# A recommender tower's start: MLP loads ahead of layer 1's filter, which two queues load; dense sums on two engines; the first maps' rests by tiles

**Trace summary.** The page is one execution under the profiler, slowest core; times in us unless marked ns, Lnnn a source line. Parts: engine busy times, 40 slices in busy tenths (PEclk is TensorE's granted clock), DMA queues, the critical chain, the costliest instruction groups (busy, mean ns, idle before and its releaser), DMA issues.

```text
span 1768.3 us, 34526 instructions
## 1 busy us (share of the span) xinstructions
PE 1717.1 (97%) x6911; PEld 1286.7 (73%) x6911; DVE 1493.7 (84%) x4779; ACT 1297.6 (73%) x4579; POOL 1431.4 (81%) x791
## 2 busy tenths in 40 slices
PE   0899999999999999999999999999999999999999
PEld 0577777777777777777777777777777777777774
DVE  2688898898888888889888888888888988888883
ACT  2477787777777778778777777777877777777774
POOL 7488888888888888888888888888888886776764
PEclk9999999999999999999999999999999999999999
DMA  4212211221221221222122122122122212212200
GB/s 101 84 47 76 79 59 62 79 73 48 80 80 44 77 79 49 72 79 65 56 80 77 44 80 79 44 77 79 52 68 80 65 55 77 77 40 76 77 1 0
DMA packets 87282, 115.79 MB, mean 65 GB/s; under 512 B 15752, under 2 KB 37576, under 8 KB 87257
## 3 DMA queue, kind: packets, MB, share of 16 engines
q1 hardware_dynamic: 78777, 110.80, 19.7%
q0 software_dynamic: 8192, 4.21, 1.4%
q10 hardware_dynamic: 288, 0.52, 0.1%
HBM read 107.22 MB, written 8.26 MB: 65 GB/s over the span
## 4 chain that ended last, share of the span: by engine, by line
PE 97%; SPq 2%; DMA 0%; DVE 0%; issue 0%; ACT 0%
PE inner L801 27%; PE inner L803 27%; PE inner L802 27%; PE maps_sum L746 12%; SPq L241 1%; PE maps_sum L741 1%; PE inner L864 1%; PE inner L783 1%; PE inner L857 0%; PE inner L852 0%; PE maps_sum L730 0%; SPq L246 0%; DMA dense_in<-in_dense_ctx 0%; SPq L255 0%; PE inner L793 0%
## 5 line engine op out<-in xcount | busy, mean ns | idle before, releaser
L498 ACT ACTIVATE scaled<-inner,fields 128x128 f32<-128x128 f32 x4096 | 1113.9, 383 | 350.1 <-PE inner L803 326.5
L670 DVE SCALAR_TENSOR_TENSOR scaled<-inner,fields,scaled 128x128 f32<-128x128 f32 x4096 | 1131.5, 342 | 195.4 <-PE inner L803 144.2
L373 POOL TENSOR_TENSOR scaled<-scaled 128x2048 f32<-128x2048 f32 (+2 forms) x384 | 1081.6, 2817 | 233.0 <-DVE scaled L670 207.1
L801 PE MATMUL inner<-filter_high,maps_low 128*128 128x512 f32 x2048 | 864.6, 422 | 1.4 <-DVE maps_low L623 1.4
L803 PE MATMUL inner<-filter_high,maps_high 128*128 128x512 f32 x2048 | 808.4, 395 | 0.0
L802 PE MATMUL inner<-filter_low,maps_high 128*128 128x512 f32 x2048 | 807.1, 394 | 0.0
L801 PEld LDWEIGHTS inner<-filter_high,maps_low 128*128 128x128 f32 x2048 | 385.7, 188 | 126.7 <-issue 25.5
L802 PEld LDWEIGHTS inner<-filter_low,maps_high 128*128 128x128 f32 x2048 | 386.4, 189 | 109.4 <-issue 30.1
L803 PEld LDWEIGHTS inner<-filter_high,maps_high 128*128 128x128 f32 x2048 | 385.4, 188 | 90.5
L359 POOL DMA_INDIRECT embedded<-in_tbl,ids_all x256 | 244.6, 956 | 69.7 <-issue 48.5
L746 PE MATMUL maps_sum<-pairs,filter_sum 128*128 128x512 f32 x512 | 240.4, 592 | 0.0
(11 more groups left out here) (75 smaller groups left out, 309.2 us busy)
## 6 DMA issues: line engine op xcount, KB each, us to landing
pairs<-wrapped_fields SPq DMA_DIRECT2D x313, 256.0 KB, 4.4
repeated<-wrapped_fields SPq DMA_DIRECT2D x63, 256.0 KB, 2.9
wrapped_fields<-early_t SPq DMA_DIRECT2D x126, 64.0 KB
embedded<-in_tbl,ids_all POOLq DMA_INDIRECT x256
top<-in_W_top SPq DMA_DIRECT2D x2, 256.0 KB, 2.9
top<-in_W_top SPq DMA_DIRECT2D x1, 512.0 KB, 4.5
pairs<-wrapped_fields ACTq DMA_DIRECT2D x2, 256.0 KB, 4.9
ids_all<-in_ids SPq DMA_DIRECT2D x1, 112.0 KB, 2.3
```

What stands on the lines that cost most here:

```text
L373: nc.gpsimd.tensor_tensor(tiles[:, :, 0:width], tiles[:, :, 0:width], tiles[:, :, width:2 * width], ALU.add).then_inc(folded, 1)
L498: last = nc.scalar.activation(scaled[:, duo, a, at:at + MAPS], s_banks[a][:, c * MAPS:(c + 1) * MAPS], ACT.Copy, scale=fields[:, par, j, i ...
L670: nc.vector.scalar_tensor_tensor(out=acc, in0=v_banks[step % 2 * 2 + a][:, c * MAPS:(c + 1) * MAPS], scalar=fields[:, par, duo * 2 + a, h: ...
L801: nc.tensor.matmul(y[:, :], low, filter1_high[:, cols], start=True, stop=False)
```

**Old kernel.**

| what | value |
|---|---|
| time, median of 3 runs | 1769.7 us (1769.18 to 1769.96) |
| the profiled execution's own time, and its span | 1770.05 us, 1768.3 us |
| PE (TensorE matmuls) busy | 1717.1 us (97%) |
| DVE (VectorE) busy | 1493.7 us (84%) |
| POOL (GpSimd) busy | 1431.4 us (81%) |
| ACT (ScalarE) busy | 1297.6 us (73%) |
| share of the chain that ended last: PE, SyncE's queue | 97%, 2% |

**Computes.**

```python
e = jnp.stack([tbl_f[ids[:, f]] for f in range(32)], axis=1)      # 1024 x 32 fields x 32 wide
x0 = prev = e
for W in (filter_0, filter_1):                                     # each W of shape (1, fields*maps before, maps)
    z = jnp.einsum('bhd,bmd->bhmd', x0, prev).reshape(b, h * m, d)
    cur = relu(jnp.einsum('bpd,pn->bnd', z, W[0]))
    prev = cur; outs.append(cur)
z = jnp.sum(jnp.concatenate(outs, axis=1), axis=-1)                # 1024 x 256
h = jnp.concatenate([z, dense_ctx], axis=1)                        # 1024 x 272
h = jnp.maximum(h @ W_top1 + b_top1, 0.0)                          # 272 x 512
h = jnp.maximum(h @ W_top2 + b_top2, 0.0)                          # 512 x 256
y = h @ W_top3                                                     # 256 x 1
```

**Modification.** It does five things. SyncE issues the MLP's eight loads, which stood behind layer 1's filter, ahead of it. Layer 1's filter is loaded by two queues: ScalarE issues the distances 1 to 7 (14 loads) ahead of its copies of layer 2's filter, SyncE the distances 8 to 15 and the ends (23 loads). The eight sums of the dense stage with the bias, all on VectorE before, go to VectorE and ScalarE in turn. The signal for the dense stage comes one gather earlier, and ScalarE copies the fields twice before it takes the second group's. The first group's maps' rests are made in two pieces, the first tile's and the others', and the first fill waits for the first piece alone.

```diff
-DENSE_WANTED = 23
+DENSE_WANTED = 22
...
+        PAIRS_BY_ACT = range(1, FIELDS // 4)
+
-        def load_pairs(queue):
+        def load_pairs(queue, distances, ends):
...
-            diagonal = bass.AP(tensor=filter0.tensor, offset=0, ap=[[(FIELDS + 1) * MAPS, FIELDS], [1, MAPS]])
-            queue.dma_start(pair_both[0:(FIELDS - 1) * DIST + 1:DIST, 0, 0, :], diagonal).then_inc(filter0_loaded, 16)
-            for s in range(1, half):
+            for s in distances:
                 at = s % DIST
                 load(s // DIST, at, FIELDS - s, s, (FIELDS - 1) * s)
                 i = FIELDS - s
                 load(s // DIST, at + i * DIST, s, (FIELDS + 1) * i + FIELDS * (s - FIELDS), (FIELDS - 1) * (FIELDS - s))
+            if not ends:
+                return
+            diagonal = bass.AP(tensor=filter0.tensor, offset=0, ap=[[(FIELDS + 1) * MAPS, FIELDS], [1, MAPS]])
+            queue.dma_start(pair_both[0:(FIELDS - 1) * DIST + 1:DIST, 0, 0, :], diagonal).then_inc(filter0_loaded, 16)
...
         def _(sp):
-            sp.wait_ge(blanks_ready, 2)
-            load_pairs(sp)
             sp.wait_ge(blanks_ready, 4)
             for k in range(2):
                 sp.dma_start(top1[:, k, :], w_top1[k * P:(k + 1) * P, :]).then_inc(top_loaded, 16)
...
             sp.dma_start(dense_in[:, :, 0:DENSE],
                          dense.rearrange("(t p) f -> p t f", p=P)).then_inc(top_loaded, 16)
+            load_pairs(sp, range(FIELDS // 4, FIELDS // 2), True)
...
         def _(act):
+            act.wait_ge(blanks_ready, 2)
+            load_pairs(act, PAIRS_BY_ACT, False)
             act.wait_ge(filter1_loaded, 16)
...
+            for n, (half, o) in enumerate(dense_steps):
+                if n % 2 == 0:
+                    continue
+                act.wait_ge(dense_summed, n + 1)
+                nc.scalar.activation(dense_hidden[o][:, half * 512:(half + 1) * 512], inner[n % RING][:, :],
+                                     ACT.Identity, bias=bias1[:, o:o + 1]).then_inc(dense_by_act, 1)
             early_can_be_taken(1)
+            nc.scalar.activation(twice[:, :, 0:FIELDS], rows_of(0), ACT.Copy).then_inc(twice_ready, 1)
             act.wait_ge(dense_wanted, 1)
             take_early(1)
-            nc.scalar.activation(twice[:, :, 0:FIELDS], rows_of(0), ACT.Copy).then_inc(twice_ready, 1)
...
         # VectorE, take_dense
                 for n, (half, o) in enumerate(dense_steps):
+                    if n % 2:
+                        continue
                     dve.wait_ge(dense_summed, n + 1)
...
-            def split_maps(G, par):
+            def split_maps(G, par, cols=slice(0, COLS), ready=maps_low_ready):
                 dve.wait_ge(maps_high_ready, G + 1)
-                nc.vector.scalar_tensor_tensor(out=maps_low[:, par, :], in0=maps_sum[:, :], scalar=0.0,
-                                               in1=maps_high[:, par, :].bitcast(fp32), op0=ALU.max,
-                                               op1=ALU.subtract).then_inc(maps_low_ready, 1)
+                nc.vector.scalar_tensor_tensor(out=maps_low[:, par, cols], in0=maps_sum[:, cols], scalar=0.0,
+                                               in1=maps_high[:, par, cols].bitcast(fp32), op0=ALU.max,
+                                               op1=ALU.subtract).then_inc(ready, 1)
...
             last_low(0, 0)
-            split_maps(0, 0)
+            split_maps(0, 0, slice(0, P), first_low_ready)
+            split_maps(0, 0, slice(P, COLS))
...
         # TensorE, contract_dense, turn_first and group
                     if n >= RING:
-                        pe.wait_ge(dense_ready, n - RING + 1)
+                        pe.wait_ge((dense_ready, dense_by_act)[n % 2], (n - RING) // 2 + 1)
...
-                pe.wait_ge(dense_ready, DENSE_STEPS)
+                pe.wait_ge(dense_ready, DENSE_STEPS // 2)
+                pe.wait_ge(dense_by_act, DENSE_STEPS // 2)
...
-                pe.wait_ge(maps_low_ready, G + 1)
+                pe.wait_ge(maps_low_ready if positive(G) else first_low_ready, G + 1)
...
+                        if not positive(G * STEPS + step) and a:
+                            pe.wait_ge(maps_low_ready, 1)
```

More of the change, by code:

```diff
@@ L206, in dlrm_tower @@
         maps_low_ready = sem("maps_low_ready")
+        first_low_ready = sem("first_low_ready")
         pooled0_added = sem("pooled0_added")
@@ L221, in dlrm_tower @@
         dense_ready = sem("dense_ready")
+        dense_by_act = sem("dense_by_act")
         twice_ready = sem("twice_ready")
```

**Predicted.** TensorE bounds the loop, so only an earlier first fill saves time: rows at 45.25 + 0.65 for copies + 8.9 to the fill, less 0.3, gives 54.5 us, a gain of 12.9 us: 1757.0 us, within 1754.5 to 1764.0.

**After the run.** Faster: a run takes 0.51% less time than it did.

The changed kernel took 1760.83 us (median of 5 runs, 1760.05 to 1761.13) against 1769.7 us: a ratio of 0.9949, 95% interval 0.9935 to 0.9964. It is faster by 8.9 us, where 12.7 us were forecast.

The account below looks back on a forecast made before the run.

Parts of the forecast that it names:

- the start of the first fill: Before TensorE's loop: the change acts only through when its first fill starts, 67.42 us before; savings there reappear at the end.
- GpSimd's signal: Start of the dense stage: the signal, one gather earlier, starts it at about 31.4 us; it ends at about 44.7 us.
- the landing of all filter loads: Loads before the dense stage: with both queues issuing at about 0.8 us a load, all has landed at about 31 us.
- the term of the sum for SyncE's issues: Loads before the dense stage: about 0.8 us per issue, filter split 14 to 23, all landed at about 31 us.
- the 54.5 us forecast: Start of TensorE's fills: 45.25 + 0.65 + 8.9 = 54.8 us, less 0.3 us, a gain of 12.9 us.
- the landing of the first batch tile's rows: Gathers before the first fill: rows there at 45.25 us at the latest, after the dense stage's 44.7 us, so the limit.
- The rival: Filter loads: two queues share one pace, last issue near 40.5 us, VectorE waits; gain about 4 us, 1766 us; no chance given.
- Slower gathers: Gathers beside crowded loads: 1.25 to 1.8 us each, 32 rows near 63 us, about 1775 us; chance of slower 0.02.
- the dense stage's sums on two engines: Dense stage: sharing the sums gives little, since the matmuls set the stage's length of 13.3 us.
- The rests of the first group's maps in two pieces: Just before the first fill: making the first maps' rests by tiles takes 0.3 us off, 54.8 to 54.5 us.

**Why the prediction was right in its direction and in its range, and four microseconds too low.**

The main cause of the gain is that layer 1's filter is loaded by two queues. SyncE's issues, about 0.8 us each, were the chain that the start waited on; ScalarE issues 14 of them beside it, from 1.2 to 12.9 us. With the split alone taken back, so that SyncE issues all filter loads behind the MLP's, the kernel took 1769.9 us against 1760.8 us with it: the whole gain is gone. The first matmul of layer 2 (the first fill) then started at 66.25 us instead of 58.15 us. With the split kept and the MLP's loads put back behind the filter, the kernel took 1758.5 us, and the first fill started at 55.28 us. So the new order of the loads, with the split, costs about 2.9 us at the first fill and 2.3 us in time. Without the split, the new order and the three small changes (the sums on two engines, the earlier signal, the rests in pieces) together are worth nothing in time (1769.9 us against 1770.0 us for the kernel before on the same chip); they were not tried one by one there.

Point by point:

- The forecast held that the change acts through the start of the first fill alone, and that what is saved there is saved at the end: right. The first fill moved by 9.3 us (67.42 to 58.15 us), the time by 8.9 us; behind the first fill the span is 1700.9 us before and 1701.0 us after.
- The forecast started the dense stage (the dense input's share of the MLP's first layer) at about 31.4 us by GpSimd's signal: right for its first part, TensorE's transposes (31.63 us). It was wrong for what follows. The forecast put the landing of all filter loads at about 31 us, with both queues issuing at 0.8 us a load; the last landed at 36.7 us. VectorE waits for it ahead of copying the transposes, so TensorE, done with them, stood 5.3 us, and the 16 dense matmuls ran from 38.92 us instead of about 34 us. This is the step that failed: the term of the sum for SyncE's issues was too small by 5.7 us, and so VectorE's wait for the filter, which the forecast let cost nothing, set the start.
- What made that term too small: the forecast had SyncE issue the MLP's loads ahead at the pace they had behind the filter, without which the 31 us do not come out. In front, SyncE's issues up to the first filter load took about 6.0 us longer than that (an estimate from the pace before): the first MLP issue, behind the 2 MB of layer 2's filter, 6.1 us, where the filter issue in the same place had taken 5.4 us; the other seven 5.9 us, where they had taken 3.6 us; and the first filter issue behind them 3.75 us, against 0.7 to 0.9 us each for those that follow. The DMA engines were full there: a busy share of 1.08 at 292 GB/s from 10 to 15 us (0.49 and 114 GB/s before). Of the 6.0 us, 3.0 us were gone when ScalarE issued no loads; the other 3.0 us stayed, and come with the MLP's loads in front. Full DMA engines alone are not shown to be the reason, since ScalarE's issues in the same stretch kept their pace of 0.83 us; whether the bytes or the many short pieces of the loads ahead count stays open.
- That this wait separates the forecast from the measurement: with VectorE's sum of the filter's halves moved behind the dense stage, and every load as late as in the changed kernel, the dense matmuls ran from 34.28 us, the first fill came at 53.24 us, and the kernel took 1756.6 us. So the wait cost 4.9 us at the first fill and 4.2 us in time, a little more than the 3.8 us by which the forecast was too low. Without it the first fill comes 1.3 us ahead of the 54.5 us forecast; that the time then matches the 1757.0 us so closely is in part luck.
- The forecast made the landing of the first batch tile's rows the limit, at 45.25 us: wrong for the change as made. In the kernel with all dense sums on VectorE, ScalarE was free to take the rows and did so at 43.86 us; in the changed kernel it came to them at 49.17 us, behind its last dense sum. With VectorE's wait for the filter gone the last dense sum ended at 44.27 us, so there the rows and the dense stage come out about level.
- The rival, that two queues share one pace and the gain is 4 us: wrong as a whole, since ScalarE's 14 issues took 11.6 us, the same 0.8 us each. It has a true part, the 3.0 us above, and it named the wait that came: VectorE at the filter ahead of the dense copies. Slower gathers, by which the kernel would have become slower, did not come: their pace stayed 1.25 us.
- That the dense stage's sums on two engines give little: right, no gain is seen. With all on VectorE one run took 1761.0 us; its first fill came at 57.51 us, 0.64 us earlier, of which 0.48 us are an earlier end of the last sum.
- The rests of the first group's maps in two pieces were to save 0.3 us: right. The first fill starts 0.35 us after the first piece's start (57.80 to 58.15 us), where it was 0.75 us (66.67 to 67.42 us): 0.4 us.

The Trainium skill, page "DMA: Bandwidth & Descriptors", section "Issuing engines are not separate DMA queues", says that loads from several engines run on the same 16 DMA engines and interleave, and that a second issuing engine saves only the sequencer's issue time. The traces agree: ScalarE took over 11.6 us of issue time, and the first fill gained 8.1 us from it, about that less the 3.0 us that SyncE lost beside it; layer 2's filter, on SyncE's queue, landed 11.8 us after its issue with ScalarE's loads beside it and 10.9 us with none. The page adds that this time is usually small beside the transfer itself. Here it was not: with loads of 1 to 31 KB at 0.8 us an issue, the DMA engines were busy at a share of 0.17 from 20 to 30 us while SyncE issued one load after another, and the measurement decides.

**What to carry to other kernels.**

Many small loads can be bound by issue: count the issues times their own length. Here, 14 of 37 issues on a second engine were worth 9.0 us. When a load is moved ahead, charge it not only by its issue time: look at what the DMA engines and the queue are doing where it comes to stand. Directly behind a bulk load, one issue on SyncE's queue took 3 to 6 us here instead of 0.8 us. And look at what the released chain meets next: an engine whose program takes another load first, as VectorE does here, makes that load the new limit. Changing the order of that program won 4.2 us more here, where moving the MLP's loads ahead had won nothing.

**What the runs showed of the hardware.**

A DMA issue on SyncE's queue, mostly 0.6 to 0.9 us for a filter load, took 5.4 to 6.2 us directly behind the 2 MB load of layer 2's filter, and 3.1 to 3.75 us directly behind the MLP's 1.1 MB. The DMA engines' share was about 1.0 or more for most of these stretches (from 4 us on in the first; from 14 to 17 us in the changed kernel's second, with 313 GB/s falling to 93 GB/s). ScalarE's 14 issues took 11.64 us in all, 0.83 us each and 1.32 us the longest: they were not held up in the same way, though they ran through the same stretch. Why the one queue was held and the other not stays open. GpSimd's gathers kept 1.25 us each through it.
